# A decoder layer on one core: normalisation moved to GpSimd, jobs moved between steps, another order of the last chain

## What was changed

GpSimd computes (x - mean) * rstd where VectorE did, for three of the four batches. In the cross attention its norm work comes after the maxima are split and the values staged. The projection of the last 1024 keys and its split go from step 90 to step 42, into another buffer, and their store from unit 11 to unit 6; two value projections go from steps 94 and 96 to 69 and 71. Other jobs move by one to five steps, the parts of the mask are fetched earlier, and the first key chunk of the cross attention is loaded without waiting for the others. In the last chain GpSimd issues two transfers that ScalarE issued, expert products and biases come in another order, the products of token tile 7 are scaled and added by VectorE, and six products of ones are run before the last transpose. The diff, with unchanged lines and small hunks cut:

```diff
@@ -60,7 +60,7 @@
 ROWS = STEPS
-KV = 104
+KV = 107
...
@@ -73,13 +73,13 @@
-RT_JOBS = {74: ("s0 spread",), 77: ("s0 y",), 90: ("k",), 98: ("count",), 100: ("flags",), KV - 1: ("km",),
-           X(1, 0): ("s1 spread",), X(1, 4): ("s1 y",), X(9, 0): ("x0 spread",), X(9, 4): ("x0 y",),
+RT_JOBS = {42: ("k",), 76: ("s0 spread",), 79: ("s0 y",), 94: ("count",), 99: ("flags",), KV - 1: ("km",),
+           X(1, 1): ("s1 spread",), X(1, 4): ("s1 y",), X(9, 1): ("x0 spread",), X(9, 4): ("x0 y",),
            X(10, 4): ("x0 logits",), X(14, 6): ("e0",), X(15, 1): ("e1",),
-           STEPS: ("x1 spread", "x1 y", "x1 logits", "e2", "e3")}
-ST_JOBS = {66: ("bias",), 85: ("s0 turn",), 88: ("s0 q",), 94: ("v0",), 96: ("v1",), KV: ("vm",),
-           X(2, 0): ("s1 turn",), X(2, 4): ("s1 q",), X(10, 2): ("x0 turn",),
-           STEPS: ("u0", "u1", "u2", "u3", "c0", "b0", "x1 turn", "u4", "u5", "u6", "u7", "c1", "b1")}
+           STEPS: ("x1 spread", "x1 y", "x1 logits", "e2", "e3", "u7")}
+ST_JOBS = {66: ("bias",), 69: ("v0",), 71: ("v1",), 86: ("s0 turn",), 88: ("s0 q",), KV: ("vm",),
+           X(2, 1): ("s1 turn",), X(2, 4): ("s1 q",), X(10, 2): ("x0 turn",),
+           STEPS: ("c0", "u0", "u1", "b0", "u2", "u3", "x1 turn", "u4", "c1", "u5", "b1", "u6")}
...
@@ -388,8 +388,6 @@
                 with sp.Fori(0, n1) as i:
-                    wait_count(sp, S("mkv"), sp.snap(i + 1))
-                    sp.dma_start(ctxm[:, :], t["ctxT"][:, ds(chunk_at(sp, i), KC)]).then_inc(S("mctx"), 16)
                     wait_count(sp, S("mk_done"), sp.snap(i + 2))
...
@@ -435,23 +433,22 @@
                     load(ctxn[:, :], t["ctxT"][:, KPAD - KS:KPAD], "ctx_in")
-                if h == 8:
-
-                    o_rows(7)
-                    o_back("s", 0, 8)
-                if h == 11:
+                if h == 6:
                     sp.wait_ge(S("rt_free"), number(RT_AT, "k"))
...
                         load(kd[:, b * DH:(b + 1) * DH, 0:KS],
-                             (kx_hi[:, 0:KS].bitcast(F32), kx_lo[:, 0:KS])[b // 2], "kd_out")
+                             (khi.bitcast(F32), kz)[b // 2], "kd_out")
+                if h == 9:
+                    o_back("s", 0, 8)
                 if h == 12:
...
                 if h == 13:
-                    more_keys()
                     sp.wait_ge(S("pen_made"), 1)
...
                         load(pd[:, k * KC:(k + 1) * KC], penr[32 * (c % 4) + c // 4:32 * (c % 4) + c // 4 + 1, :], "pen_out")
+                if h == 14:
+                    more_keys()
                     sp.wait_ge(S("pen_out"), 16 * 5)
...
@@ -532,7 +529,7 @@
                 if m >= 2:
-                    h = (m - 2) * 4 // 5
+                    h = (m - 2) * 3 // 4
                     pool.wait_ge(S("mask_used"), m - 1)
...
@@ -545,11 +542,15 @@
-            def inverse_std(a, ph):
+            def normalise(a, ph):
                 k, w = NORMS[a, ph], tiles(ph)
...
                 g_.tensor_tensor(rstd[:, w], rstd[:, w], mhalf[:, :], ALU.pow).then_inc(S("std"), 1)
+                pool.wait_ge(S("std"), k)
+                for q in range(4 * ph, 4 * ph + 4):
+                    g_.tensor_scalar(x[:, q, :], x[:, q, :], mv[:, q, 0:1], rstd[:, q:q + 1],
+                                     ALU.subtract, ALU.mult).then_inc(S("xn"), 1)
...
@@ -614,20 +615,19 @@
                     g_.tensor_copy(bv_wide[:, :], bv_x[:, :].to_broadcast([P, P])).then_inc(S("bias_tile"), 1)
-                if m == 8:
+                if m == 10:
                     pool.wait_ge(S("q_out"), 64)
+                    pool.wait_ge(S("kd_out"), 64)
                     g_.tensor_copy(Vx[:, :, :, DH:VW], real[:, :].unsqueeze(2).unsqueeze(3).to_broadcast([P, NB, HEADS, 1])) \
...
                     g_.memset(mxc[:, :, :, :], LOWEST).then_inc(S("mx_init"), 1)
-                if m == 14:
-                    inverse_std("s", 0)
+            normalise("s", 0)
             pool.wait_ge(S("mask_added"), 2 * QT)
             g_.tensor_copy(acc, acc8).then_inc(S("mask_counts"), 1)
-
+            low_x_queries(0)
             pool.wait_ge(S("st_free"), number(ST_AT, "bias"))
             step(g_.tensor_tensor(bo_sum[:, :], bo_sum[:, :], bo["x"][:, :], ALU.add))
-            low_x_queries(0)
             next_bias(0)
...
@@ -688,13 +688,16 @@
+                pool.dma_start(ctxm[:, :], t["ctxT"][:, (NP - 1) * KC:NP * KC]).then_inc(S("mctx"), 16)
+                load_rows(0, 0)
+                load_rows(0, 1)
+                load_cols(0, 0)
+                stage_v(0, 0)
                 pool.wait_ge(S("kd_more"), 65)
+                load_rows(0, 2)
+                load_cols(0, 1)
                 pool.wait_ge(S("mv_done"), 2)
-                for part in range(3):
-                    load_rows(0, part)
-                for half in range(2):
-                    load_cols(0, half)
-                    stage_v(0, half)
+                stage_v(0, 1)
                 for part in range(3):
...
@@ -706,11 +709,11 @@
                         load_rows(j + 2, 2)
-                    norm_work(j)
                     if j + 1 < UNITS:
...
                         stage_v(j + 1, 0)
+                    norm_work(j)
                     if j + 3 < UNITS:
...
@@ -797,20 +802,26 @@
+
+            pool.wait_ge(S("o_copied"), 2 * UNITS)
+            for q in range(2, 4):
+                pool.dma_start(aTr[P - DH - 64 * (1 - q // 2):P - 64 * (1 - q // 2), (q % 2) * 256:(q % 2 + 1) * 256],
+                               osb[32 * q:32 * q + DH, 1, :]).then_inc(S("o_last"), 16)
             upper_experts(0, 0, 2)
+            pool.wait_ge(S("st_free"), number(ST_AT, "b0"))
+            pool.wait_ge(S("f_sum"), 4 * 4)
+            add(x[:, 0:4, :], x[:, 0:4, :], be_rows[0])
             upper_experts(0, 2, 4)
-            pool.wait_ge(S("st_free"), number(ST_AT, "b0"))
-            add(be_rows[0], be_rows[0], e_sum[0][:, :, :])
-            pool.wait_ge(S("f_sum"), 4 * 4)
-            g_.tensor_tensor(x[:, 0:4, :], x[:, 0:4, :], be_rows[0], ALU.add).then_inc(S("bias_in"), 1)
+            pool.wait_ge(S("xn"), 16)
+            g_.tensor_tensor(x[:, 0:4, :], x[:, 0:4, :], e_sum[0][:, :, :], ALU.add).then_inc(S("bias_in"), 1)
             pool.wait_ge(S("f_var"), 4)
...
             upper_experts(1, 0, 2)
+            pool.wait_ge(S("st_free"), number(ST_AT, "b1"))
+            add(be_rows[1][:, 0:2, :], be_rows[1][:, 0:2, :], e_sum[1][:, 0:2, :])
             upper_experts(1, 2, 3)
-            upper_experts(1, 3, 4)
-            pool.wait_ge(S("st_free"), number(ST_AT, "b1"))
-            g_.tensor_tensor(be_rows[1], be_rows[1], e_sum[1][:, :, :], ALU.add).then_inc(S("bias_in"), 1)
+            g_.tensor_tensor(be_rows[1][:, 2, :], be_rows[1][:, 2, :], e_sum[1][:, 2, :], ALU.add).then_inc(S("bias_in"), 1)
...
@@ -953,11 +964,11 @@
             def last_keys():
-                dve.wait_ge(S("mask_used"), 2 * QT - 1)
+
                 dve.wait_ge(S("in_w"), 16 * 15)
                 src = ready("k")[:, 0:KS]
-                ch(v.tensor_scalar(kx_hi[:, 0:KS], src, bk_x[:, 0:1], None, ALU.add))
-                freed(v.scalar_tensor_tensor(out=kx_lo[:, 0:KS], in0=src, scalar=bk_x[:, 0:1], in1=kx_hi[:, 0:KS].bitcast(F32),
+                ch(v.tensor_scalar(khi, src, bk_x[:, 0:1], None, ALU.add))
+                freed(v.scalar_tensor_tensor(out=kz, in0=src, scalar=bk_x[:, 0:1], in1=khi.bitcast(F32),
                                              op0=ALU.add, op1=ALU.subtract))
...
@@ -1036,10 +1049,6 @@
                                     ALU.subtract, ALU.mult).then_inc(S(name), 1)
-
-            def norm(k, ph):
-                dve.wait_ge(S("std"), k)
-                normalised(x, ph, "xn")
...
@@ -1079,6 +1088,17 @@
                 dve.sem_inc(S("rt_free"), 1)
+
+            def last_upper_experts():
+
+                bank = ready("u7")
+                for e in range(4):
+                    if e:
+                        dve.wait_ge(S("f_sum"), 32 + e)
+                    v.scalar_tensor_tensor(
+                        out=x[:, 7, :], in0=bank[:, e * D:(e + 1) * D], scalar=lg[:, 5, 7, 4 + e:5 + e], in1=x[:, 7, :],
+                        op0=ALU.mult, op1=ALU.add).then_inc(S("f_sum"), 1)
+                dve.wait_ge(S("f_sum"), 36)
...
@@ -1099,37 +1119,31 @@
                     v.tensor_scalar(bq["x"][:, :], bq["x"][:, :], SCALE, None, ALU.mult).then_inc(S("bias_moved"), 1)
-                if s == 72:
+                if s == 74:
                     sums_back(1)
-                if s == 74:
+                if s == 76:
                     spread_rows("s", 0)
-                if s == 77:
+                if s == 79:
                     dve.wait_ge(S("in_bo"), 48)
                     residual("s", 0)
-                if s == 82:
-                    norm(1, 0)
-                if s == 90:
+                if s == 42:
                     last_keys()
-                if s == 98:
+                if s == 94:
```

(116 more changed lines are left out.)

## The computation

```python
x = _layernorm(x + attn(x, Wq, bq, Wk, bk, Wv, bv, Wo, bo))       # K, V: one head for all 16
Q = query @ Wq.T + bq; K = key @ Wk.T + bk; V = value @ Wv.T + bv  # cross, 16 heads of 8
scores = einsum('bhqd,bhkd->bhqk', Q, K) / sqrt(8)
scores = where(mask == 0, -1e9, scores)
x = _layernorm(x + softmax(scores) @ V @ Wo.T + bo)
logits = x @ router_w.T + router_b; probs = softmax(logits)
y = (x @ expert_w[e].T + expert_b[e]) for e = argmax(probs)
x = _layernorm(x + y * max(probs))
```

## Baseline

| | |
|---|---|
| time, median of 3 runs | 511.49 us (510.14 to 514.06) |
| the profiled execution | 511.81 us, span 510.2 us |
| TensorE (PE) busy | 456.7 us, 90% |
| VectorE (DVE) busy | 413.6 us, 81% |
| ScalarE (ACT) busy | 362.9 us, 71% |
| GpSimd (POOL) busy | 227.5 us, 45% |
| maxima of a row product pair, VectorE | 1.22 us each, one a step |
| exponential, ScalarE | 0.60 us each, two a step |
| stores of the last keys (kd<-big) | 4 of 512 KB, 5.5 us each to landing |

### Profiler output for the unedited kernel

One profiled execution on the slowest core, in us unless ns is written; L12 is line 12 of the kernel. 1 busy time (PEld: TensorE's weight loads), 2 busy tenths in 40 slices (PEclk: granted clock), 3 DMA queues, 4 the chain that ended last, 5 costly groups with the idle time before them and its releaser, 6 DMA issues.

```text
span 510.2 us, 10802 instructions
## 1 busy us (share of the span) xinstructions
PE 456.7 (90%) x3904; PEld 179.3 (35%) x3905; DVE 413.6 (81%) x564; ACT 362.9 (71%) x708; POOL 227.5 (45%) x331
## 2 busy tenths in 40 slices
PE   7999999997868979999978969999979989999791
PEld 2433333332423433333423323333433333333440
DVE  5999999998897768999876967999977989951362
ACT  6248888887655546888656857888757778878633
POOL 5834899774892000523234442444442344320342
PEclk9899999999997989999988998999998999999876
DMA  5769986675610473212311391222211122110001
GB/s 135 296 171 298 288 303 229 228 262 187 249 42 2 149 152 68 86 34 70 90 48 31 105 148 39 62 64 64 76 40 46 54 64 62 45 36 25 4 10 35
DMA packets 24661, 56.09 MB, mean 110 GB/s; under 512 B 6410, under 2 KB 16024, under 8 KB 22556
## 3 DMA queue, kind: packets, MB, share of 16 engines
q0 software_dynamic: 7424, 37.76, 22.8%
q1 hardware_dynamic: 16280, 17.24, 13.3%
q10 hardware_dynamic: 900, 0.35, 0.3%
HBM read 45.60 MB, written 9.18 MB: 107 GB/s over the span
## 4 chain that ended last, share of the span: by engine, by line
PE 62%; DVE 16%; DMA 6%; issue 5%; ACT 5%; POOL 3%; SPq 2%; ACTq 0%; POOLq 0%; DVEq 0%
PE O L1457 24%; PE ST L1694 11%; PE ST L1484 7%; PE RT L1687 6%; DVE mxs L912 5%; PE RT L1472 4%; DMA Qs<-mxr 3%; DVE mxc L928 3%; ACT prob L1252 3%; DMA Kc<-kd 2%; DVE x L1037 2%; PE RT L1581 2%; PE O L1433 1%; SPq L315 1%; DMA od_s<-osb 1%
## 5 line engine op out<-in xcount | busy, mean ns | idle before, releaser
L1252 ACT ACTIVATE prob<-ST 128x512 f32<-128x512 f32 x512 | 278.4, 598 | 64.4 <-PE ST L1484 28.0
L928 DVE TENSOR_REDUCE mxc<-RT 128x2 f32<-128x1024 f32 x128 | 151.6, 1224 | 25.5 <-PE RT L1687 25.1
L912 DVE TENSOR_REDUCE mxs<-RT 128x2 f32<-128x1024 f32 x128 | 152.8, 1222 | 15.9 <-PE RT L1472 13.8
L1694 PE MATMUL ST<-Qs,Kc 64*128 64x512 f32 x320 | 121.2, 462 | 4.2 <-DMA Kc<-kd 4.0
L1687 PE MATMUL RT<-Kr,Qs 64*128 64x512 f32 (+1 forms) x384 | 117.2, 409 | 0.4 <-DVE mxc L928 0.2
L1457 PE MATMUL O<-prob,vst 128*9 128x256 f32 x1280 | 101.6, 390 | 3.7 <-ACT prob L1252 3.0
L671 POOL DMA_DIRECT2D Kr<-kd x96 | 47.8, 502 | 123.3 <-PE RT L1687 107.5
L1484 PE MATMUL ST<-Qs,Kself 64*128 64x512 f32 x256 | 96.8, 452 | 5.2 <-DMA Qs<-mxr 5.1
L1472 PE MATMUL RT<-Kself,Qs 64*128 64x512 f32 x256 | 91.6, 469 | 2.3 <-DVE Kself L883 0.9
L1457 PE MATMUL O<-prob,Vs 128*9 128x256 f32 x1024 | 81.0, 388 | 0.7
L1694 PEld LDWEIGHTS ST<-Qs,Kc 64*128 64x128 f32 x320 | 51.9, 190 | 71.9 <-issue 38.3
(11 more groups left out here) (208 smaller groups left out, 335.4 us busy)
## 6 DMA issues: line engine op xcount, KB each, us to landing
big<-in_mask POOLq DMA_DIRECT2D x16, 1664.0 KB, 7.1
Kc<-kd POOLq DMA_DIRECT2D x64, 80.0 KB, 2.1
Kr<-kd POOLq DMA_DIRECT2D x64, 64.0 KB, 2.1
od_s<-osb SPq DMA_DIRECT2D x16, 128.0 KB, 3.5
kd<-big SPq DMA_DIRECT2D x4, 512.0 KB, 5.5
Qs<-qd_x SPq DMA_DIRECT2D x8, 256.0 KB
od_x<-osb SPq DMA_DIRECT2D x14, 128.0 KB, 1.7
Qs<-qd_s SPq DMA_DIRECT2D x12, 128.0 KB, 5.4
```

Of the source, the lines that this page charges most:

```text
L912: freed(v.tensor_reduce(mxs[:, h % 2, c2, :].rearrange("p (f t) -> p f t", f=2)[:, :, q], bank[:, :].rearrange("p (f k) -> p f k", f=2), A ...
L928: return v.tensor_reduce(o[:, :, u % 4], src, AX.X, ALU.max)
L1252: freed(nc.scalar.activation(prob[:, s % SLOTS, f * HALF:(f + 1) * HALF], bank[:, :], ACT.Exp))
L1694: mm = mmul(o[:, :], Kc[STACK[f], b * P:(b + 1) * P], Qs[STACK[f], j, :], start=True, stop=not gen, skip_group_check=True)
```

## A guess before measuring

The prediction took TensorE as the bound, VectorE and ScalarE close behind. Its terms, 6 + 7 + 2.5 + 3.5 = 19 us, were cut to 17.5 for reappearing waits, off 511.5: 494.0 us, range 487 to 502.

## Measured

Faster: a run takes 4.9% less time than it did.

The changed kernel takes 485.73 us (median; 483.12 to 488.68) against 510.81 us before: ratio 0.951, 95% interval 0.942 to 0.959. The profiled execution took 487.9 us, its span is 486.0 us.

The account below looks back on a forecast made before the run.

Parts of the forecast that it names:

- the waits at the unit boundaries: Between attention units: TensorE waits 7.0 us for normalised x and 8.2 for split maxima; about 6 and 7 us expected back.
- The wait for normalised x: Before TensorE transposes x: 7.0 us of waiting, about 6 expected back by transposing a step later and relieving VectorE.
- The waits for the maxima: At unit starts: 8.2 us behind GpSimd's norm work or additions, about 7 expected back with norm work behind the maxima.
- The last chain: The tail after the attention units: 2.5 us from reordering its head, about 3.5 us net behind the last expert product.
- the forecast of some 3.5 us: Tail: table load, bias work and GpSimd's addition nearly all leave the path, VectorE gets unit seven's products; 3.5 us net.
- the 2.5 us forecast at its head: Tail: the new order overlaps most of ScalarE's 1.42 us transfer issue and TensorE's 1.90 us of expert products; 2.5 us.
- The last keys in unit 5: Self attention: taking the last keys in unit 5 moves equal work and was counted as nothing.
- The slower case: Earlier masks and 2 MB key stores delay maxima transfers, masks finish too late for first normalisation: 518 us; over 1% slower 0.04.

## Review

### Why the prediction was wrong

It forecast 494.0 us, 487 to 502, and the kernel took 485.7, down from 510.8: the direction was right, the size too small. The main cause of the outcome is that two chores of GpSimd no longer hold up work on which TensorE waits: a conversion of the mask sums, which ran just when VectorE had to normalise, and the norm work of the cross attention, which stood ahead of the split of the maxima. With two small edits of the old kernel that do only this (the conversion waits for the first normalisation; norm work stands behind the maxima), it took 493.3 us against 510.2: 16.9 of the 25 us, with VectorE still doing all the normalising.

**The step that failed: pricing the waits at the unit boundaries.** The forecast took the waits listed for TensorE, 7.0 us for normalised x and 8.2 us for the maxima, and expected 13 us of them back. In the profiled executions those two small edits alone shortened self and cross attention by 17.8 us (7.3 and 10.5). A wait cost more than its length. The changed kernel gained 21.9 us up to the end of the last unit; most of the rest came with the early projection of the last keys, a term put at nothing.

- The wait for normalised x was 5.6 us long, in the eleventh unit, and the unit shrank by 8.0 us, from 20.96 to 12.95. Behind the idle time TensorE ran at a granted clock of 0.55 for 7 us. With 22 products of ones run during the wait, in one run, the clock stayed at 1.00 and the unit took 18.43 us; x came only 0.3 us sooner, so some 2.3 us of the price were clock. The Trainium skill, page "TensorE: Matmul & The Clock Gate", part 1 ("What's actually happening"), says that the throttled state is the default and activity releases it; the trace agrees, with 0.55 behind 5.6 idle us and 1.00 when they were filled.
- The other 1.4 us of the 7.0 did not stand at a unit boundary at all but in the last chain, where VectorE normalises in both kernels. There the wait grew to 3.1 us.
- The waits for the maxima were priced at 7 us. With the norm work moved behind them in the old kernel, and nothing else, the listed waits fell by 6.9 us and the cross attention by 10.6 us. The granted clock of the units concerned rose from 0.93 and 0.97 to 1.00, and TensorE's busy time there fell by 3.8 us for as many products. The order on GpSimd was the right mechanism; what was missed is the clock.

**The cause of the first wait was not seen.** The forecast held that the normalisation came late because of its place and VectorE's load, to be cured by a later transpose and by taking the work off VectorE. But VectorE's four operations took 7.18 us, one of them 5.87 us where the median is 0.34, while GpSimd's 5.73 us conversion of the mask sums ran. With the conversion held back until they were done, the old kernel's four operations took 1.65 us, the unit 13.15 us, and the kernel 503.5 us against 509.3. With the first normalisation put back on VectorE in the new kernel (489.0 us), VectorE met the last third of the conversion and one operation took 1.93 us, until the conversion ended. The Trainium skill, page "SBUF — State Buffer", section "Who interferes with whom", states a rule for this: whichever of the two engines issues first gets a pair of ports that VectorE and GpSimd share for its whole instruction; VectorE's `tensor_scalar` can need them, its `tensor_reduce` on this chip never does. The traces agree in that the normalising operation lasted until the conversion ended, while five reductions of maxima ran beside the same conversion in 5.74 us. In the new kernel's case GpSimd had clearly begun first, by 3.9 us; in the old kernel VectorE's operation is recorded 0.07 us ahead of the conversion (147.55 and 147.62 us), so this trace doesn't show who issued first. So moving the work to GpSimd helped here by keeping VectorE's operation and the conversion apart, with the conversion behind the normalising; beside the new kernel with this normalisation back on VectorE the unit is 1.6 us shorter (12.95 us instead of 14.55), and holding the conversion back in the old kernel gave 7.8 us by itself.

**The last chain was priced too high**: 6 us forecast, 2.3 measured. (The old chain took 36.4 to 37.7 us in the six traces that have it, the new one 35.1 in both of its own, so the gain is 1.3 to 2.6 us.) Behind the last expert product the forecast of some 3.5 us held: from its end to VectorE's addition it is 3.2 us instead of 6.6. But that product itself ends 26.1 us after ScalarE's last copy of sums, with which the chain begins, instead of 24.5, and the trace shows the transposed weights (0.93 us) and the bias product (1.15 us) ahead of it on TensorE now: what left the path behind came back in front. Of the 2.5 us forecast at its head 2.2 were there when the residual was added (6.5 us after the copy instead of 8.7). But ScalarE's table load then came late, behind the scaling of the expert products, and took back 1.4 us: VectorE waited 1.77 us for the square root instead of 0.36. No run took the last chain apart.

**The last keys in unit 5** (counted from 0) were counted as nothing, as equal work moved. Added to the two small edits they gave 1.6 us by the medians, not told apart from nothing; in the profiled executions the self attention became 3.4 us shorter. In their old place TensorE waited 2.2 us for the transfer of a unit's maxima, issued right behind the 2 MB of keys on the same queue, and the granted clock of the two units there was 0.96 and 0.94; with the keys moved the wait was 0.2 us and the clock 1.00.

**The slower case**, that masks and key stores hold up the transfers of maxima, came true in one place: a wait of 2.5 us at the seventh unit, which lasts 13.8 us instead of 10.35. With the keys moved and the masks left as they were, that unit took 10.35 us, so the keys alone don't make this wait. The twelfth unit, from whose neighbourhood the keys are gone, made up for it with 11.3 us instead of 18.0.

What stays open is the difference between the kernel with both edits and the moved keys (491.7 us) and the changed one (485.7 us): 6 us by the medians, some 4 us in the profiled executions. The last chain holds 2.6 us of it there and the cross attention 2.2, of which 1.4 us lie within what two executions of the same stage differ by. No run took the rest of the change apart.

### What to carry to other kernels

Where a wait ends with an instruction of VectorE, look at that instruction's longest duration beside its median, and at what GpSimd ran meanwhile: a long GpSimd operation that nobody needs soon should not start just before a short VectorE one on which TensorE waits. Price an idle stretch of TensorE with the clock behind it, read from the next stretch of the trace; here 5.6 us cost 7.8. See too what is issued behind a large store on the same queue: work of equal size can cost more in one place than in another. When jobs are taken from behind the last product of a chain, check what they now stand in front of.

### What the hardware showed unexpectedly

- A VectorE operation of 0.34 us took 5.87 us while one GpSimd conversion of 5.73 us ran; begun 3.9 us into the conversion it took 1.93 us. Five reductions beside the same conversion took 5.74 us, no longer than elsewhere (1.23 us each at most).
- A 128x128 operation with two per-partition scalars took 0.34 us on VectorE and 0.8 us on GpSimd (four in 3.15 us).
- After waits of 2.5 us and less in the cross attention the mean clock over three units was 0.93 and 0.97; without them 1.00. After a wait of 5.6 us it was 0.55 for 7 us. In the seventh unit of the new kernel TensorE was busy throughout from 100 to 106.5 us at a clock of 1.00, then stood idle for 2.5 us, and from 110 to 112 us the clock was 0.50.
